# Where the side work falls between the scans of a hybrid block: three digit strings replaced by one list per stage

## What was changed

The three strings of 128 digits (first, middle and last batch) go. One tuple for each stage takes their place; a batch's list is the tuples of its stages, filled up with zeros. The number of visits is the same: 183 in the first batch, 230 in a middle one, 65 in the last.

```diff
 VISITS = {
-    "first": "1001050933111001021210021110010210022220211011101011101121221831"
-             "1111101111110221350505676672215213011154020200001000000000101000",
-    "middle": "1101040001300002100605686653404111011111011203211303032111131101"
-              "314110d222121131260505234541516241430041091220000000000200001000",
-    "last": "3000120110002010210105023204210122131101010112114111130000100000"
-            "0000000000000000000000000000000000000000000000000000000000000000",
+    "merge": (1, 1, 0, 2, 0, 6, 1, 0, 1, 6),
+    "ffn2": (1, 1, 7, 2, 1, 8, 6, 6, 6, 3, 3, 3),
+    "lat": (4, 0, 0, 2, 3, 0, 0, 3, 1, 0, 1, 3, 3, 1, 2, 3),
+    "att": (0, 3, 2, 0, 2, 0, 3, 0, 5, 1, 1, 0, 2, 2, 0, 0, 2, 3, 1, 1, 1, 1,
+            3, 4, 2, 1, 1, 0, 2, 0, 1, 1, 1, 2, 1, 2, 2, 5, 0, 4, 0, 0, 0, 3),
+    "ffn1": (2, 12, 0, 7, 6, 6, 6, 2, 4, 0, 2),
+    "early": (5, 0, 3, 0, 2, 0, 5, 2, 0, 0, 2, 1, 0, 0),
+    "late": (2, 2, 0, 0, 0, 0, 0, 0, 0, 0, 0, 1, 2),
 }
 
 
 def pace(b):
 
 
-    visits = VISITS["first" if b == 0 else "last" if b == B - 1 else "middle"]
-    return [int(n, 36) for n in visits]
+    stages = ["merge"]
+    if b >= 1:
+        stages += ["ffn2"]
+    if b + 1 < B:
+        stages += ["lat", "att", "ffn1", "early", "late"]
+    out = [n for s in stages for n in VISITS[s]]
+    assert len(out) <= 2 * NU, len(out)
+    return out + [0] * (2 * NU - len(out))
```

## What the kernel has to compute

```python
x = x + attention(layernorm(x))      # 16 heads, latent width 32, rope, causal softmax
x = x + ffn(layernorm(x))            # fp4 quantize-dequantize, silu(gate) * up, down (256 -> 704 -> 256)
x = x + mamba(layernorm(x))          # two directions, 512 inner channels, 16 states
x = x + ffn(layernorm(x))

# inside mamba, for each direction:
def step(h, inp):
    dAt, dBut, ct = inp
    h = dAt * h + dBut
    y = jnp.einsum('bdn,bn->bd', h, ct)
    return (h, y)
```

## Where the time went without the edit

| what | value |
|---|---|
| median of 3 runs | 3764.45 us (3756.79 to 4051.8) |
| profiled execution | 3749.42 us, span 3747.6 us |
| TensorE matmul busy | 3261.2 us (87%) |
| VectorE busy | 3030.6 us (81%) |
| GpSimd busy | 2139.7 us (57%) |
| ScalarE busy | 1991.2 us (53%) |
| granted TensorE clock | 0.957 of full speed |
| chain that ended last | PE 59%, DVE 19%, issue 9%, ACT 7%, POOL 4% |

### Its profile

One profiled execution on the slowest core, in us unless ns is written; L12 is line 12 of the kernel. 1 busy time (PEld: TensorE's weight loads), 2 busy tenths in 40 slices (PEclk: granted clock), 3 DMA queues, 4 the chain that ended last, 5 costly groups with the idle time before them and its releaser, 6 DMA issues.

```text
span 3747.6 us, 40277 instructions
## 1 busy us (share of the span) xinstructions
PE 3261.2 (87%) x12819; PEld 1729.4 (46%) x12819; DVE 3030.6 (81%) x4258; ACT 1991.2 (53%) x3811; POOL 2139.7 (57%) x1333
## 2 busy tenths in 40 slices
PE   7967989899879998899888998889988999888877
PEld 3633544355534554355443555435543455434424
DVE  5356888997988869888797987898788886989885
ACT  2545665447564565546654466544755456554442
POOL 2016864666555855549545585366655576556691
PEclk9988999999999999999999999999999999998988
DMA  3007645743465544745347453574446654475680
GB/s 95 1 18 261 205 161 192 264 163 135 138 234 202 186 136 153 265 141 207 133 146 274 159 180 119 181 262 160 141 137 222 213 183 130 142 259 202 219 278 31
DMA packets 203667, 649.30 MB, mean 173 GB/s; under 512 B 34237, under 2 KB 45504, under 8 KB 197312
## 3 DMA queue, kind: packets, MB, share of 16 engines
q1 hardware_dynamic: 203456, 646.72, 50.8%
HBM read 595.26 MB, written 51.38 MB: 173 GB/s over the span
## 4 chain that ended last, share of the span: by engine, by line
PE 59%; DVE 19%; issue 9%; ACT 7%; POOL 4%; DMA 1%; SPq 1%; POOLq 0%; DVEq 0%; ACTq 0%
PE banks L1344 24%; PE banks L1613 11%; PE banks L1536 7%; DVE banks L890 6%; PE banks L1349 5%; PE banks L1384 5%; DVE sb_arena L897 4%; PE banks L1512 3%; ACT banks L1311 3%; PE banks L1358 2%; POOL sb_arena L1026 2%; ACT sb_arena L1080 2%; DVE sb_arena L801 1%; DVE sb_arena L606 1%; DVE sb_arena L611 1%
## 5 line engine op out<-in xcount | busy, mean ns | idle before, releaser
L1026 POOL TENSOR_TENSOR sb_arena<-sb_arena 128x1024 f32<-128x1024 f32 x512 | 1207.2, 2359 | 457.7 <-PE banks L1613 185.5
L890 DVE TENSOR_TENSOR_SCAN banks<-banks,sb_arena 128x512 f32<-128x512 f32 x999 | 1169.9, 1215 | 191.3 <-ACT banks L1311 142.5
L1311 ACT ACTIVATE banks<-sb_arena,sb_neg_a 128x512 f32<-128x512 f32 x1024 | 665.1, 681 | 911.4 <-DVE sb_arena L897 894.9
L1613 PE MATMUL banks<-sb_arena,sb_ident 128*128 128x512 f32 x1740 | 877.0, 623 | 201.0 <-DVE sb_arena L897 127.7
L1080 ACT ACTIVATE sb_arena<-banks 128x512 f32<-128x512 f32 (+2 forms) x720 | 358.6, 516 | 569.2 <-PE banks L1349 358.7
L897 DVE TENSOR_TENSOR sb_arena<-banks,sb_arena 128x512 f32<-128x512 f32 x999 | 635.3, 676 | 0.0
L1613 PEld LDWEIGHTS banks<-sb_arena,sb_ident 128*128 128x128 f32 x1740 | 320.5, 195 | 586.3 <-DVE sb_arena L897 219.7
L1349 PE MATMUL banks<-sb_ident,sb_arena 128*128 128x128 f32 (+1 forms) x2082 | 340.5, 285 | 176.9 <-POOL sb_arena L931 69.8
L755 DVE TENSOR_REDUCE sb_nmax<-banks 128x1 f32<-128x512 f32 (+3 forms) x352 | 224.3, 637 | 243.7 <-PE banks L1539 243.6
L1349 PEld LDWEIGHTS banks<-sb_ident,sb_arena 128*128 128x128 f32 (+1 forms) x2082 | 238.7, 144 | 390.9 <-ACT sb_arena L1080 141.9
L1344 PE MATMUL banks<-sb_w_gu,sb_arena 128*128 128x352 f32 x1024 | 355.8, 495 | 1.6 <-ACT sb_arena L1080 1.6
(11 more groups left out here) (130 smaller groups left out, 4192.5 us busy)
## 6 DMA issues: line engine op xcount, KB each, us to landing
sb_arena<-rows_bc SPq DMA_DIRECT2D x1024, 512.0 KB, 4.6
kept_xc<-sb_arena SPq DMA_DIRECT2D x16, 1024.0 KB, 4.5
kept_z<-sb_arena SPq DMA_DIRECT2D x16, 1024.0 KB, 4.6
sb_arena<-kept_xc SPq DMA_DIRECT2D x64, 256.0 KB, 5.6
sb_arena<-kept_z SPq DMA_DIRECT2D x63, 256.0 KB, 5.1
kept_zs<-sb_arena SPq DMA_DIRECT2D x8, 1024.0 KB, 4.5
sb_arena<-kept_zs SPq DMA_DIRECT2D x8, 1024.0 KB, 8.8
sb_xin<-in_x SPq DMA_DIRECT2D x8, 512.0 KB, 6.7
```

The costliest lines, as they stand in the source:

```text
L890: v.tensor_tensor_scan(products if e == 1 and shared(K) else factors, factors, products, 0.0, ALU.mult, ALU.add).then_inc(V.sem, V.mark("s ...
L1026: nc.gpsimd.tensor_tensor(dBu[K % SLOTS], u[:, p % 2].unsqueeze(1).to_broadcast([P, 2, T]), rows_b[K % BS], ALU.mult).then_inc(G.sem, G.ma ...
L1311: nc.scalar.activation(psum[:, e], dt[:, (K // NQ) % 2], ACT.Exp, scale=neg_a[:, s, m, 2 * q + e:2 * q + e + 1]).then_inc(A.sem, A.mark("d ...
L1613: mm = pe.matmul(psum[:, YB], ident[:, :], dBu[K % SLOTS][:, e], start=(q == 0 and e == 0), stop=(q == NQ - 1 and e == last))
```

## A guess before measuring

TensorE and VectorE were taken to share the bound, with work per engine unchanged. From 3764 us, six middle batches took off 30, the first added 10, the last took off 5: 3739, called 3740 us, range 3670 to 3830.

## Measured

New time over old: 1.0329, so slower.

| | before | after |
|---|---|---|
| median | 3760.31 us (9 runs, 3753.28 to 4051.8) | 3881.76 us (9 runs, 3878.41 to 3891.7) |
| ratio | | 1.0329, 95% interval 1.0318 to 1.034 |
| span of the profiled execution | 3747.6 us | 3884.0 us |
| TensorE busy | 3261.2 us (87%) | 3306.3 us (85%) |
| VectorE busy | 3030.6 us (81%) | 2991.4 us (77%) |

A forecast was written before the change was run, and what follows sets the result against it.

The forecast's parts named there:

- The step that failed: Attention of a middle batch: six more units fill idle VectorE and cost TensorE 0.62 to 1.25 us each, 4 to 7 us.
- The merge: Middle batches: both engines near full in the merge, so each unit leaving saves 1.25 to 3.8 us, six save 8 to 23.
- The units that left the latents: Middle batches: latents go from 10.5 units to 8, counted among the six units saving 1.25 to 3.8 us each.
- The part behind the front: Middle batches: first feed-forward and late preparation lose units, early preparation and an empty tail gain some; no separate size given.
- First batch: Latents go from 14 units to 8, which reappear in a tail without side work at about 4 us each; 10 us added.
- Last batch: Side work ends after 10.5 units instead of 29; 53.5 then run at the pure rate, first ten denser; 5 us gained.
- The way to the other side: Merge and feed-forward in 10.5 units starve scans, 12 us lost in seven batches, about 3845 us; slower by over 2%: 0.20.

## Afterwards

### Why the prediction was wrong

It forecast 3740 us from 3764: the six middle batches 5 us shorter each, the first 10 us longer, the last 5 us shorter. Measured were 3881.76 us against 3760.31, 121.5 us slower, ratio 1.0329.

**The main cause** is the front of the six middle batches: merge, feed-forward of the batch before, latents and attention. There the new list lets TensorE idle for 26.6 us a batch where the old one let it idle for 13.9, at nearly the same TensorE work (275.8 and 274.0 us), and the front takes 302.4 instead of 287.9 us. By stage, in batch 3, the merge got 7.1 us shorter, the feed-forward with the way to the first latents 2.0 and the latents 0.7 us longer, and the attention 19.0 us longer. With the old digits put back in that part of the middle batches alone (two empty slots behind it were dropped to make room) the kernel took 3780.27 us (from 3881.76), 101.5 of the 121.5 us, and the front 287.9 us again.

**The step that failed** is that six more units of scans in the attention would fill idle VectorE time and cost only TensorE's sums for them, 4 to 7 us. A unit is two scans with their products and sums. From the last latents to the last projection the new list holds 44 scans instead of 34 and takes 145.8 us instead of 126.8. TensorE's work grew by 8.2 us, already more than was forecast, for five units. The other 10.8 us are new TensorE idle time, which the sum left out. By the trace 7.8 of them are state sums that wait for GpSimd's addition of the two states (1.0 us before, 8.8 after), which waits for VectorE's multiplication.

VectorE's idle time there (before, 33.8 of 126.8 us) was mostly a wait for scores, 28.8 us. With ten scans more that wait was still 28.4 us and the idle time 33.7, so none of it was filled, and the stretch grew by VectorE's 19.0 us of new work. The Trainium skill, in "PSUM — Partial Sum Buffer", section "Engine vs sequencer instructions", calls the queues of ScalarE, VectorE and GpSimd strictly first in, first out; by that rule work put ahead of a maximum delays it even where the engine has time to spare, and this stretch agrees, with its 28.8 and 28.4 us. It is no fixed price: in the first batch of the kernel before, the same stretch held 50 scans in 147.7 us, 16 more than in a middle batch for 20.9 us, 1.3 each, and VectorE was idle for only 24.3 us. That row lay in the trace of the kernel before and gives 2.6 us a unit, twice what the prediction allowed at most; the new order made it 3.8.

Three runs tried other readings of this stretch. Another pattern of its digits, with the same number of units, made the kernel 20 us slower; TensorE's wait for the additions fell from 8.8 to 1.3 us and its wait for ScalarE's copies rose from 6.3 to 15.0. Without GpSimd's additions TensorE worked 14.0 us more in it and it grew by only 2.8 us, as TensorE's idle time fell by 11.2: TensorE's work did not bound it in the changed kernel. Whether the additions did is not shown, since their work was moved onto TensorE, which was then busy for 141.3 of 148.6 us. And with the old digits of merge and attention put back alone the kernel stayed at 3880.43 us: the merge took its 7.1 us again, and the attention, with its old 34 scans, took 135.7 us behind the new feed-forward and latents, so that only 10.2 of its 19.0 us came back.

**The merge: right in sign, at the low end of its size.** Forecast was a saving of 1.25 to 3.8 us a unit, for six units. The merge lost five units and saved 7.1 us, 1.4 a unit, as TensorE was full there and a unit leaving it takes only its sums along. The range ran up to VectorE's full price because both engines looked near full in a 50 us slice of the kernel before; cut at the stage's own ends, TensorE was at 100% and VectorE at 87%. The units that left the latents were given the merge's price too, but two scans fewer saved nothing there (37.8 and 38.4 us).

**The part behind the front** came out near the nothing that the prediction gave it: 159.1 us before, 159.7 after, with two scans more. The convolutions of the preparation held no scan and now hold four, for 7.8 us, where VectorE was already full; the first feed-forward holds four fewer and got 8.0 us shorter.

**First batch: right in sign, a third of the size.** Forecast 10 us, measured 31.4 us. The tail's price was right, 24.4 us for six more units. What was missing is that the units came from cheap places: ten scans that left the latents saved 9.7 us, and six fewer in the attention's run of maxima saved nothing (122.9 and 123.1 us). The start of the batch, up to its first latents, took 8.0 us more with two more scans, at a granted clock of 0.74 instead of 0.79; how much of that is the clock's is not shown. With five units moved back from the tail to the latents the batch got 4.5 us shorter.

**Last batch: wrong in sign.** Forecast 5 us gained, measured 12.0 us lost, and 12 us came back with the old list. Up to the end of its feed-forward, 32 scans fewer saved 50.2 us (1.6 each); the same scans beside no side work cost 62.2 us (1.9 each). The price of a unit alone was read correctly, but the scans it replaced were cheaper.

**The way to the other side** that the prediction named, 12 us lost in each of seven batches because merge and feed-forward are packed into 10.5 units, came near in size, 15 us a middle batch, but not in place: batch 3 reaches the end of that feed-forward after 110 us where it took 114. That the sizes agree is luck.

The lower clock (0.957 to 0.943 over the kernel) is no part of the front's loss: there it was granted 0.99 and 0.98, and TensorE's work grew by 1.8 us of 14.5.

What stays open is which digits of the front do the damage. With the old merge and attention, the old unit numbers and the same 84 scans, the new digits of feed-forward and latents still made the front 302.9 us long against 287.9; the two were not tried apart. In the new list as it stands the loss shows up in the attention, but with its old digits about half of its 19.0 us stays. Partial returns moved the TensorE gaps to another stage (with one unit more in the latents, into the latents: 45.9 instead of 38.5 us), and only the whole sequence closed them.

### What to carry to other kernels

A unit of background work has no price of its own; it costs what the engine that is full beside it has to do for it, and what the waits add. For the same instructions that was 0.7 us a scan beside the merge, between nothing and 1.25 in the latents, between 1.0 and 1.9 in the attention and 2.0 alone. Read the price from stretches cut at the stage's own instructions, with the busy time of every engine and the count of the background work, and take idle time of an engine inside a chain of waits as latency until a row shows that it can be filled. Where the trace holds the same stage twice with different counts, as the first and the middle batches here, that row gives the price. Interleavings fitted as a sequence need not come apart into stages: putting back two of four stages gave 1 us, all four 101.5 us.

### What the runs showed of the hardware

The same order of issue gave the same time very sharply: with the same 84 slots in two kernels that differ elsewhere the front of batch 3 took 287.89 and 287.92 us. And a small shift changed it: with the attention begun one unit later, after a longer run of latents, the same digits with the same 34 scans took 130.29 us instead of 135.66.
